# Two-layer transformer with expert retrieval: second-layer matmuls in pairs of units on alternating strips, one pool of five PSUM banks, new orders

## The edit

The calls `max1` and `sc1` now issue two units at once. The two units lie in different strips of 32 partitions and write to different banks; in `max1` their matmuls alternate between the strips. The three turn banks and three score banks become one rotation of five, and the value products have two banks, one for each half of a batch. TensorE adds four of the eight expert rows in place of three, VectorE four in place of five. The first layer's projection has two buffers. The plans of TensorE, ScalarE and VectorE are new: for one, the scores of layer 1 of batch 0 stood right behind those of layer 0 of batch 1, and stand now behind batch 2's maxima.

```diff
-ON_PE = 3
-RING, PROBS, SCORES, TURNS = 4, 4, 3, 3
+ON_PE = 4
+RING, PROBS, BANKS = 4, 4, 5
...
-    sc0:1.28 sc0:1.29 sim:2.1 add:0.28 sc0:1.30 pv0:1.13 sc0:1.31 pv0:1.14 nm1:0.1 sc1:0.0 pv0:1.15 sc1:0.1 sc1:0.2 qkv0:2.0
-    pv1:0.0 add:0.29 sc1:0.3 sc1:0.4 turnq:0.0 ctx0:1.0 pv1:0.1 quant:0.0 sc1:0.5 sc1:0.6 sc1:0.7 pv1:0.2 sc1:0.8 pv1:0.3
-    flip0:1.0 sc1:0.9 ctx1:0.0 proj0:1.0 add:0.30 pv1:0.4 sc1:0.10 sc1:0.11 add:0.31 max0:2.0 pv1:0.5 max0:2.1 max0:2.2 max0:2.3
...
+    sc0:1.28 add:0.26 pv0:1.12 pv0:1.13 sc0:1.29 add:0.27 pv0:1.14 sc0:1.30 sc0:1.31 nm1:0.0 max1:0.2 pv0:1.15 max1:0.3 qkv0:2.0
+    ctx0:1.0 add:0.28 norm0:3.0 max1:0.4 flip0:1.0 up:3.0 proj0:1.0 add:0.29 up:3.1 up:3.2 add:0.30 up:3.3 max1:0.5 max0:2.0
+    keep:3.0 add:0.35 sim:3.0 nm0:2.0 sc1:0.0 sc1:0.1 add:0.36 pv1:0.0 pv1:0.1 turnq:0.0 sc1:0.2 sc1:0.3 quant:0.0 ctx1:0.0
+    pv1:0.2 sc1:0.4 pv1:0.3 sim:3.1 pv1:0.4 sc1:0.5 add:0.37 sc0:2.0 sc0:2.1 sc0:2.2 sc0:2.3 sc0:2.4 pv1:0.5 sc0:2.5 pv0:2.0
...
-             "ctx1": TT, "flip1": 1, "proj1": 1}
-PER_CALL = dict({k: 1 for k in PER_BATCH}, fold=2, sim=2, qkv0=2, ctx0=TT)
+             "sc0": UNITS[0], "sc1": UNITS[1], "ctx1": TT, "flip1": 1, "proj1": 1}
+PER_CALL = dict({k: 1 for k in PER_BATCH}, fold=2, sim=2, qkv0=2, ctx0=TT, max1=2, sc1=2)
...
-        proj = sb("proj", [P, TT, D])
+        proj = sb("proj", [P, 2, TT, D])
...
-        turn = [pb(f"turn{n}", [P, 512]) for n in range(TURNS)]
-        scores = pb("scores", [P, SCORES, 512])
-        outs = pb("outs", [P, OUT_BLOCKS // 2 * S])
+        turn = [pb(f"turn{n}", [P, 512]) for n in range(BANKS)]
+        outs = [pb(f"outs{n}", [P, OUT_BLOCKS // 2 * S]) for n in range(2)]
...
-            def max1(b, m):
-                u, tq, tk = quad_of(m)
-                if m in (0, QUADS[1]):
+            def max1(b, n):
+
+                units = [quad_of(AT_ONCE * n + i) for i in range(AT_ONCE)]
+                _, tq, tk = units[0]
+                if n in (0, FIRST_HALF[1]):
                     if b == 0:
                         pe.wait_ge(halves, 2)
                     pe.wait_ge(drained["qkv1"], projections(b, tq))
-                ps, q, k = bank("max1", UNITS[1] * b + m), slice(tq * P, (tq + 1) * P), slice(tk * P, (tk + 1) * P)
+                q, k = slice(tq * P, (tq + 1) * P), slice(tk * P, (tk + 1) * P)
                 near = tq == tk
-                if near:
+                to = [bank("max1", UNITS[1] * b + AT_ONCE * n + i) for i in range(AT_ONCE)]
+                for ps in to if near else ():
                     mm(ps[:, :].rearrange("p (j k) -> p j k", k=P), full(identb),
                        maskb[:, :].unsqueeze(1).broadcast_to([P, QUAD, P]), start=True, stop=False)
                 for j in range(QUAD):
-                    ins = mm(ps[:, j * P:(j + 1) * P], q1[lane(u), j, q], k1[lane(u), k], start=not near,
-                             stop=not near or j == QUAD - 1)
-                ins.then_inc(filled["max1"], 1)
+                    last = j == QUAD - 1
+                    for ps, (u, _, _) in zip(to, units):
+                        ins = mm(ps[:, j * P:(j + 1) * P], q1[lane(u), j, q], k1[lane(u), k], start=not near, stop=not near or last)
+                        if last:
+                            ins.then_inc(filled["max1"], 1)
...
-            def score_bank(layer, n):
-                at = nth[layer, n]
-                if at >= SCORES:
-                    other, k = scored[at - SCORES]
-                    pe.wait_ge(exp_done[other], k + 1)
-                return at % SCORES
-
             def sc0(b, m):
                 if m == 0:
                     if b == 0:
@@ -760,38 +754,40 @@
                     pe.wait_ge(nmax_in, 16 * (b + 1))
                 u, kc, pair = pair_of(m)
                 hd = QUAD * u + 2 * pair
-                mm(scores[:, score_bank(0, UNITS[0] * b + m), :], stackk[:, u, kc * P:(kc + 1) * P], stackq[:, hd:hd + 2, :],
+                mm(bank("sc0", UNITS[0] * b + m)[:, :], stackk[:, u, kc * P:(kc + 1) * P], stackq[:, hd:hd + 2, :],
                    start=True, stop=True).then_inc(scores_ready[0], 1)
 
-            def sc1(b, m):
-                u, tq, tk = quad_of(m)
-                if m in (0, QUADS[1]):
+            def sc1(b, n):
+                units = [quad_of(AT_ONCE * n + i) for i in range(AT_ONCE)]
+                _, tq, tk = units[0]
+                if n in (0, FIRST_HALF[1]):
                     pe.wait_ge(drained["nm1"], TT * b + tq + 1)
                 q, k = slice(tq * P, (tq + 1) * P), slice(tk * P, (tk + 1) * P)
-                to = scores[:, score_bank(1, UNITS[1] * b + m), :].rearrange("p (j q) -> p j q", q=P)
                 near = tq == tk
-                if near:
-                    mm(to, full(identb), maskT[:, :].unsqueeze(1).broadcast_to([P, QUAD, P]), start=True, stop=False)
-                mm(to, k1[lane(u), k], q1[lane(u), :, q], start=not near, stop=True).then_inc(scores_ready[1], 1)
-
-            def values_wait(layer, b, n):
-
+                to = [bank("sc1", UNITS[1] * b + AT_ONCE * n + i)[:, :].rearrange("p (j q) -> p j q", q=P) for i in range(AT_ONCE)]
+                for ps in to if near else ():
+                    mm(ps, full(identb), maskT[:, :].unsqueeze(1).broadcast_to([P, QUAD, P]), start=True, stop=False)
+                for ps, (u, _, _) in zip(to, units):
+                    mm(ps, k1[lane(u), k], q1[lane(u), :, q], start=not near, stop=True).then_inc(scores_ready[1], 1)
+
+            def outs_for(layer, b, n):
+
+                half = int(n >= FIRST_HALF[layer])
                 earlier = handed[("pv0", "pv1")[layer], b, 0]
-                if n == FIRST_HALF[layer]:
-                    pe.wait_ge(ctx_in[layer], 2 * b + 1)
-                elif n == 0 and earlier:
-                    pe.wait_ge(ctx_in[int(earlier[0][2])], 2 * earlier[1] + 2)
+                if n in (0, FIRST_HALF[layer]) and earlier:
+                    pe.wait_ge(ctx_in[int(earlier[0][2])], 2 * earlier[1] + half + 1)
                 pe.wait_ge(exp_done[layer], UNITS[layer] * b + AT_ONCE * (n + 1))
+                return outs[half]
 
             def pv0(b, n):
                 if n == 0:
                     pe.wait_ge(drained["qkv0"], 2 * (b + 1))
-                values_wait(0, b, n)
+                to = outs_for(0, b, n)
                 for i in range(AT_ONCE):
                     u, kc, pair = pair_of(AT_ONCE * n + i)
                     second = u % QUAD // 2
                     strip, lead = 2 * (u % 2) + pair, WIN * u + (0 if second else LEAD)
-                    ins = mm(outs[WIN * strip:WIN * (strip + 1), :], v0[:, kc, lead:lead + WIN],
+                    ins = mm(to[WIN * strip:WIN * (strip + 1), :], v0[:, kc, lead:lead + WIN],
                              probs[:, nth[0, UNITS[0] * b + AT_ONCE * n + i] % PROBS, :],
                              start=(not second and kc == 0), stop=(second == 1 and kc == TT - 1))
                 ins.then_inc(pv_done[0], 1)
...
-                fn(probs[:, at % PROBS, :], scores[:, at % SCORES, :], ACT.Exp).then_inc(exp_done[layer], 1)
+                fn(probs[:, at % PROBS, :], ps[:, :], ACT.Exp).then_inc(exp_done[layer], 1)
...
-                fn(ctxT[:, OUT_BLOCKS // 2 * half:OUT_BLOCKS // 2 * (half + 1), :], outs[:, :], ACT.Copy).then_inc(ctx_in[layer], 1)
+                fn(ctxT[:, OUT_BLOCKS // 2 * half:OUT_BLOCKS // 2 * (half + 1), :], outs[half][:, :], ACT.Copy).then_inc(ctx_in[layer], 1)
```

More of the change, by code:

```diff
@@ L74 @@
 PE_PLAN = """
[L75 to L90, removed]
@@ L95 @@
[L95 to L112, removed]
@@ L113 @@
[L113 to L120, removed]
+    norm0:0.0 up:0.0 up:0.1 up:0.2 fold:0.0 up:0.3 down:0.0 sim:0.0 sim:0.1 qkv0:0.0 keep:0.0 add:0.0 max0:0.0 max0:0.1 add:0.1
@@ new lines @@
+    max0:0.2 max0:0.3 max0:0.4 max0:0.5 max0:0.6 max0:0.7 add:0.2 max0:0.8 max0:0.9 max0:0.10 add:0.3 max0:0.11 max0:0.12
+    max0:0.13 max0:0.14 max0:0.15 max0:0.16 max0:0.17 add:0.4 max0:0.18 max0:0.19 max0:0.20 max0:0.21 max0:0.22 norm0:1.0
+    add:0.5 up:1.0 up:1.1 add:0.6 up:1.2 up:1.3 max0:0.23 max0:0.24 max0:0.25 max0:0.26 max0:0.27 max0:0.28 add:0.7 down:1.0
+    max0:0.29 max0:0.30 max0:0.31 add:0.8 sim:1.0 keep:1.0 sim:1.1 nm0:0.0 sc0:0.0 add:0.9 sc0:0.1 sc0:0.2 sc0:0.3 sc0:0.4
+    sc0:0.5 pv0:0.0 sc0:0.6 pv0:0.1 sc0:0.7 sc0:0.8 sc0:0.9 pv0:0.2 sc0:0.10 sc0:0.11 pv0:0.3 sc0:0.12 sc0:0.13 pv0:0.4 sc0:0.14
@@ new lines @@
+    sc0:0.15 pv0:0.5 sc0:0.16 add:0.10 pv0:0.6 pv0:0.7 sc0:0.17 add:0.11 sc0:0.18 pv0:0.8 sc0:0.19 sc0:0.20 sc0:0.21 sc0:0.22
+    sc0:0.23 pv0:0.9 sc0:0.24 pv0:0.10 sc0:0.25 sc0:0.26 sc0:0.27 pv0:0.11 sc0:0.28 sc0:0.29 pv0:0.12 sc0:0.30 sc0:0.31 pv0:0.13
+    add:0.12 pv0:0.14 pv0:0.15 qkv0:1.0 ctx0:0.0 norm0:2.0 up:2.0 flip0:0.0 add:0.13 proj0:0.0 add:0.14 add:0.15 up:2.1 up:2.2
+    up:2.3 max0:1.0 add:0.16 max0:1.1 max0:1.2 max0:1.3 max0:1.4 max0:1.5 max0:1.6 down:2.0 add:0.17 max0:1.7 max0:1.8 max0:1.9
@@ new lines @@
```

(48 more changed lines are left out.)

143 lines of the change are left out of this document (71 added, 72 removed).

## The program it belongs to

```python
# layer 0: 32 query heads of 8 on 8 key groups, no mask
xn = _layernorm(x)
s = softmax(Q @ K^T / sqrt(8)) @ V @ wo + bo
# its gate: h = W_down(silu(W_up xn)); two top-8 lists per head, summed, top-8 again
de, ue = down_embed[indices], up_embed[indices]      # (b, t, 8 heads, 8 picks, 128 / 256)
z = silu((h . de) * softmax(sc)); out = sum(z * ue)
x = x + s * silu(out)
# layer 1: 16 query heads of 16 on 4 key groups, causal mask, position bias
xn = _layernorm(x)
s = softmax(mask(Q @ K^T / 4 + bias)) @ V @ Wo + bo
# its gate: int8 quantised xn times int8 weight, rescaled
x = x + s * silu(quantised_linear(xn))
```

## The kernel as it stood

| | |
|---|---|
| median of 3 runs | 1032.55 us (1011.61 to 1032.82) |
| the profiled execution | 1030.36 us, span 1028.5 us |
| TensorE matmuls, busy | 643.4 us (63%) |
| VectorE, busy | 592.0 us (58%) |
| GpSimd, busy | 506.2 us (49%) |
| ScalarE, busy | 257.5 us (25%) |
| mean granted TensorE clock | 0.733 of full speed |

### Profiler output for the unedited kernel

The page is one execution under the profiler, slowest core; times in us unless marked ns, Lnnn a source line. Parts: engine busy times, 40 slices in busy tenths (PEclk is TensorE's granted clock), DMA queues, the critical chain, the costliest instruction groups (busy, mean ns, idle before and its releaser), DMA issues.

```text
span 1028.5 us, 9592 instructions
## 1 busy us (share of the span) xinstructions
PE 643.4 (63%) x2418; PEld 347.6 (34%) x2435; DVE 592.0 (58%) x2701; ACT 257.5 (25%) x659; POOL 506.2 (49%) x523
## 2 busy tenths in 40 slices
...
GB/s 220 96 227 61 140 119 143 102 123 118 166 182 147 114 107 114 90 112 128 159 131 113 153 135 62 122 94 134 136 103 122 123 124 72 122 67 57 1 11 11
DMA packets 43882, 117.38 MB, mean 114 GB/s; under 512 B 10479, under 2 KB 17775, under 8 KB 43410
## 3 DMA queue, kind: packets, MB, share of 16 engines
...
q10 hardware_dynamic: 396, 0.20, 0.1%
HBM read 113.52 MB, written 3.01 MB: 113 GB/s over the span
## 4 chain that ended last, share of the span: by engine, by line
PE 35%; DVE 32%; another core or an unknown queue 17%; issue 11%; ACT 3%; DMA 1%; SPq 0%; ACTq 0%; DVEq 0%
DVE nmax L1258 6%; DVE acc L1250 6%; DVE hot L1225 6%; PE turn L726 5%; PE experts L860 5%; PE outs L794 5%; PE scores L775 4%; PE scores L763 3%; PE outs L805 2%; DVE topi L1138 2%; PE turn L840 1%; DVE bestp L1156 1%; PE turn L607 1%; PE turn L723 1%
## 5 line engine op out<-in xcount | busy, mean ns | idle before, releaser
L561 POOL DMA_INDIRECT rows<-experts_table,idx x512 | 495.5, 968 | 421.0 <-PE experts L860 178.7
L710 PE MATMUL turn<-stackk,stackq 125*128 125x256 bf16 x256 | 61.7, 355 | 172.5 <-DVE nmax L1258 105.4
L860 PE MATMUL experts<-rows,diag 128*128 128x256 f32 x384 | 136.6, 509 | 49.4 <-ACT diag L1074 31.0
L1031 ACT ACTIVATE probs<-scores 128x512 f32<-128x512 f32 x176 | 99.1, 596 | 210.0 <-remote 73.1
L1250 DVE SCALAR_TENSOR_TENSOR acc<-rows,zs,acc 128x256 f32<-128x256 f32 x304 | 126.6, 478 | 17.5 <-remote 9.8
L860 PEld LDWEIGHTS experts<-rows,diag 128*128 128x128 f32 x384 | 93.0, 256 | 86.8 <-issue 35.8
L1258 DVE TENSOR_REDUCE nmax<-turn 128x2 f32<-128x512 f32 x128 | 83.8, 684 | 62.3 <-remote 34.2
L1225 DVE CUSTOM_DVE_ANT_0 hot<-rows,h 128x128 f32<-128x128 f32 x512 | 114.8, 285 | 7.7 <-issue 5.5
L710 PEld LDWEIGHTS turn<-stackk,stackq 125*128 125x128 bf16 x256 | 21.1, 111 | 215.4 <-DVE nmax L1258 128.3
L794 PE MATMUL outs<-probs,v 128*32 128x512 f32 x256 | 79.6, 705 | 14.6 <-issue 12.8
L1074 ACT ACTIVATE diag<-ident,zs 128x128 f32<-128x128 f32 x192 | 62.8, 392 | 74.0 <-DVE zs L1235 47.0
...
## 6 DMA issues: line engine op xcount, KB each, us to landing
rows<-experts_table,idx POOLq DMA_INDIRECT x512
...
```

What stands on the lines that cost most here:

```text
L561: nc.gpsimd.indirect_dma_start(rows[:, slot, c, :], None, tab, bass.IndirectOffsetOnAxis(ap=idx[:, b % 2, t, TOP * h + c:TOP * h + c + 1], ...
L710: ins = mm(ps[:, t * S:(t + 1) * S], stackq[r, m, t * P:(t + 1) * P], stackk[r, m // QUAD, :], start=True, stop=True)
L860: ins = mm(experts[:, s // FH, :], diag[:, g % 2, k, :], rows[:, g % RING, k, PRIV:ROW], start=(s % FH == 0 and k == 0), stop=(s % FH == F ...
L1031: fn(probs[:, at % PROBS, :], scores[:, at % SCORES, :], ACT.Exp).then_inc(exp_done[layer], 1)
```

## On the chip

New time over old: 0.941, so faster.

The changed kernel took 959.55 us (median of 10 runs, 954.29 to 970.46), against 1027.36 us (1011.61 to 1032.82, 10 runs) for the kernel before. The ratio is 0.941, with a 95% interval of 0.936 to 0.946: about 60 us, or 5.9%, less. Ratio and interval are taken over fast executions alone, so they aren't the quotient of the medians (0.934), while the profile before is of a slow one, 1030.36 us. The profiled execution of the changed kernel took 954.3 us. The spans of the two profiles are 1028.5 and 952.5 us, 76 us apart: differences between rows of the two are shares of these 76 us, and not of the 60.

What follows compares the result with a forecast made beforehand. No engine alone bounds the kernel; the chain is spread over maxima, expert sums and both attentions. 1032 us less 45 (27 + 12 + 10 + 5 - 9) gives 987; predicted 985 us, between 950 and 1018.

Steps and rivals of the forecast that it cites:

- That pairs shorten TensorE's work: In `max1` and `sc1` on TensorE, two row strips run side by side, halving both stretches: 46 of 92 us, 27 counted.
- flat allowance: For `max1` and `sc1`, only 27 of the 46 us saved on the chain counted, since other work takes its place.
- The 2.00 us that the forecast set beside the 0.98 us: On TensorE, one two-record `sc1` unit took 2.00 us, partly at lower clock; a four-record pair of value products 0.98 us.
- The fourth expert row: Expert sums: TensorE 45 us busier, VectorE 31 us less; on the chain 9 us more and 12 us less counted.
- Five banks and a second output bank: In `max0`, five banks let TensorE run ahead, 10 us; the second output bank spares waits at the half, 5 us.
- The way to the other side: Row strips don't overlap, fourth expert row costs 17 us, scores wait for slow readers: about 1045 us; chance of slower 0.08.

## Review

### Why the prediction was right, and which terms were mis-sized

The forecast was 985 us, between 950 and 1018, as a sum of 45 us off; measured were 959.55 us against 1027.36 us, ratio 0.941 (0.936 to 0.946), some 60 us off. The mechanism was right and its two main terms were too small, the banks' above all.

**The main cause is two causes of about the same size, each worth more beside the other.** First, matmuls of two units (a unit is one key group of the second layer with its four heads) on different strips of 32 rows run side by side, so that two units take TensorE as long as one: sixteen records of the second layer's maxima in 1.16 us, where eight took 1.15 us, and four records of its scores in 1.13 us, where two took 1.12 us. Their busy time on TensorE fell from 120.2 to 62.7 us. With the units issued one after the other again, and all else new, the kernel took 994.29 us, ratio 0.979: the pairs, added last, give 39 us of the 60. Second, one rotation of five PSUM banks, with orders that use it: a kernel with the old orders and banks, but with pairs and with four expert rows on TensorE, has a ratio of 0.980, and new orders and the pool (with them a second output bank and a second buffer for the first layer's projection), added last, give the 3.9% from there to 0.941, 40 us. The two can't be summed. Pairs alone, put into the kernel before, give 18 us (995.79 us, ratio 0.983), and everything but the pairs gives 22 us (ratio 0.979); 40 us from the parts singly, 60 us together. By the intervals the excess of about 20 us is uncertain by some 12 us. That each removes what holds the other back is a reading of the waits, given below.

**That pairs shorten TensorE's work: right.** The forecast took it from the value products, where a pair on two column strips took 0.98 us. It halved the 92 us that maxima and scores of the second layer had on the chain, and of the 46 us it counted 27, as an allowance for other work that takes the path's place. In the old orders the pairs were worth 18 us (10 to 25 by the interval), in the new ones 39 us. The step that was off is this flat allowance. In the old orders the trace points to the banks as what takes the place: with the pairs alone TensorE waited 120.0 us for the reductions of the first layer's maxima, 105.4 us before, and 35.9 us for exponentials, 24.0 us before. There was also better evidence in the trace of the kernel before than the one used: where two units of the scores stood side by side, four records took 1.13 us and two took 1.12 us. (The 2.00 us that the forecast set beside the 0.98 us was at half clock: the granted clock from 710 to 716 us was 0.50.) The Trainium skill, in "TensorE: Matmul & The Clock Gate", Part 3 on row and column tiling, says that small matmuls whose operands lie in different strips of rows run concurrently; the two units in 1.13 us agree.

**The stretch behind the last gather of expert rows, and the clock: not in the sum.** There TensorE's work hides behind no gather, and the stretch fell from 95 to 67 us between the two profiled executions. TensorE's busy time in it fell from 87.7 to 54.8 us. Part of that is the clock: the granted clock of the stretch was 0.84 before and 1.00 after, and a unit of the maxima took 2.07 us in the parts at half clock and 1.15 us at full clock. Much of what either cause is worth shows here: with the units one after the other the stretch is 34 us longer than in the changed kernel, TensorE busy for 92.0 of its 101 us at a clock of 0.75, and with the five banks divided 28 us longer than with them in common, at 0.78. As an estimate, if busy time goes as the clock, the 92.0 us at 0.75 would be 69 us at full speed, so that the clock makes some 23 of those 34 us. No run holds the clock fixed; how much of the two causes goes by way of it stays open. The Trainium skill, in "TensorE: Matmul & The Clock Gate", Part 1 on the clock gate, says that activity releases the throttle of the clock; here the stretch in which TensorE was busier (92% of it) had the lower clock, so the rule alone would not have told the side.

**The fourth expert row: right that it is nearly neutral.** The forecast had 9 us more on TensorE's side and 12 us less on VectorE's, 3 us net. Taking the row back to VectorE gave 959.83 us, ratio 0.945 (0.940 to 0.951), not told from the changed kernel's 0.941 (0.936 to 0.946). The busy time moved by less than forecast: 33 us on TensorE (166.6 against 133.5 us) where the sum had 45, and 26 us on VectorE where it had 31. Why it is nearly neutral can be read from GpSimd, which waits for whichever of the two gives back the slot last: 66.7 us for VectorE and 95.6 us for TensorE with four rows, 82.3 and 79.8 us with three. The sum is 162 us both times.

**Five banks and a second output bank: counted with 15 us, and too low.** New orders and banks together gave 40 us. The forecast saw that TensorE waited 105.4 us for the reductions, but reasoned that VectorE must do each of them all the same, and gave 10 us. It took the wait for one between two engines. Behind TensorE in its order stand the expert sums, and behind them the slots that GpSimd waits for: its wait for TensorE fell from 178.7 to 95.6 us, and all its idle time before gathers from 421.0 to 370.8 us. Dividing the same five banks into three for general use and two for scores, at the same orders, cost 85 us: 1040.43 us (ratio 1.020) against 955.57 us (ratio 0.929) when they were in common. TensorE's wait for the reductions was 100.8 us and 29.1 us, GpSimd's wait for TensorE 212.6 us and 70.3 us, and its last gather started at 945.1 us and 886.0 us. Orders were given no term at all. The runs don't part them from the pool: the new ones on a divided pool are slower than the old ones on theirs (1.020 against 0.980 with the same work, but with two banks for scores in place of three), and the old ones on the common pool would deadlock, so that they were not run on it. What the second output bank and the second buffer of the projection give by themselves also stays open. The output bank can't be taken out of the new kernel alone: the new orders start the first value product of one layer's batch before the last of the other, so they need two.

**How much was luck.** The measured time lies in the stated range, 10 us above its lower end. The terms were 27 us for pairs and 15 us for banks, where the runs give 39 and 40 us with each added last; the sum came as near as 45 to 60 us because the 39 and the 40 both hold the some 20 us that come only when both changes are there. The forecast didn't work that out.

**The way to the other side** was that strips of rows do not overlap, that the fourth expert row costs its 17 us, and that a common rotation makes scores wait for slow readers. None came about: two units take 1.13 us, the fourth row is not told from zero, and TensorE's wait for the exponentials' banks is 20.6 us after and 24.0 us before. Scores do wait for a reader of another stage now, a reduction of the second layer's maxima on VectorE, but once, for 11.2 us.
